# Three row buffers in the first expert pass, and expert weights copied by a GpSimd transfer in the tile loop

## The diff under test

In the first pass `b_xnw` gets three slots, each with a semaphore of its own, and `apply` of group g waits for the scatters of group g-3. The context buffer `b_ctxs` becomes a view of `b_yw`, which the first pass doesn't use. In the tile loop the copy of an expert's weights (639 KB) leaves ScalarE: GpSimd issues a transfer from SBUF to SBUF, three tiles ahead. TensorE's order of a tile becomes rows of t+1, rest of t, down of t-2 (before t-1), up of t, transpose back of t-2; ScalarE's and VectorE's orders follow it.

```diff
@@ -707,6 +707,7 @@
 
 
         with ExitStack() as st:
+            SLOTS = 3
             rows = [min(P, SH - j * P) for j in range(ST)]
             DOWN_PARTS = [(slice(0, ST - 1), P), (slice(ST - 1, ST), rows[ST - 1])]
             wsh = sb(st, "b_wsh", [P, 2, ST * P], F32R)
@@ -731,7 +732,7 @@
             one = sb(st, "b_one", [P, P], BF16)
             zeros = sb(st, "b_zeros", [P, TC * RW])
 
-            xnw = sb(st, "b_xnw", [P, 2, 2, GB, RW])
+            xnw = sb(st, "b_xnw", [P, SLOTS, 2, GB, RW])
             xh = sb(st, "b_xh", [P, 2, GT], F32R)
             xl = sb(st, "b_xl", [P, 2, GT], F32R)
             lgs = sb(st, "b_lgs", [P, GB, E])
@@ -754,7 +755,6 @@
             ew2 = sb(st, "b_ew2", [P, GB])
             hg = sb(st, "b_hg", [P, 2])
             wkv = sb(st, "b_wkv", [P, 2, D])
-            ctxs = sb(st, "b_ctxs", [M, 2, GB, D])
             cT = sb(st, "b_cT", [P, GB * M])
             kT = sb(st, "b_kT", [P, GB * M])
             vs = sb(st, "b_vs", [M, GB, D])
@@ -785,6 +785,7 @@
             xt = xnw[:, :, :, :, :].rearrange("p s c b d -> p (s c) b d")
             wt = sb(st, "b_wt", [P, 4, TC])
             yw = sb(st, "b_yw", [P, 2, TC, D])
+            ctxs = yw[0:M, :, :, :]
 
             psG = [bank(st, f"b_psG{s}") for s in range(2)]
             psU = [bank(st, f"b_psU{s}") for s in range(2)]
@@ -835,7 +836,7 @@
             idx_ready = sem("b_rows_ready")
             wstep = sem("b_weight_step")
             w_ready = sem("b_weights_ready")
-            scattered = [sem("b_scattered_even"), sem("b_scattered_odd")]
+            scattered = [sem(f"b_scattered{s}") for s in range(SLOTS)]
             g_done = sem("b_gate_done")
             u_done = sem("b_up_done")
             sg_ready = sem("b_silu_ready")
@@ -852,7 +853,7 @@
             padded = sem("b_pads_zeroed")
 
             t_loaded = [sem(f"b_tile_loaded{i}") for i in range(4)]
-            t_weights = sem("b_tile_experts")
+            t_weights = [sem(f"b_tile_experts{i}") for i in range(4)]
             t_stored = [sem("b_tile_stored_even"), sem("b_tile_stored_odd")]
             tx_done = sem("b_tile_xT_done")
             txh = sem("b_tile_xh")
@@ -947,8 +948,8 @@
                     sp.dma_start(xs[SPARE:SPARE + TT, :].rearrange("(p c) d -> p (c d)", c=TC), zeros[:, :])\
                       .then_inc(padded, 16)
                     sp.wait_ge(padded, 16 * (E + 1))
-                    for s in range(2):
-                        sp.wait_ge(scattered[s], 16 * 2 * GB * (NG // 2))
+                    for s in range(SLOTS):
+                        sp.wait_ge(scattered[s], 16 * 2 * GB * len(range(s, NG, SLOTS)))
                     sp.wait_ge(xT_done, NG)
                     sp.wait_ge(k_stored, 16 * NG)
                     sp.wait_ge(v_stored, 16 * NG)
@@ -979,7 +980,7 @@
                         if g >= 1:
                             pe.wait_ge(k_ready, g)
                         for b in range(GB):
-                            i = pe.transpose(psT[:, b * P:(b + 1) * P], xnw[:, g % 2, 0, b, 0:D], ident[:, :])
+                            i = pe.transpose(psT[:, b * P:(b + 1) * P], xnw[:, g % SLOTS, 0, b, 0:D], ident[:, :])
                         i.then_inc(xT_done, 1)
 
                     def logits(g):
@@ -1125,9 +1126,6 @@
                         return pe.matmul(ps, wh3, xh[:, s, :], start=False, stop=True)
 
                     def tile_up(t, i):
-                        pe.wait_ge(t_weights, t + 1)
-                        pe.wait_ge(txh, t + 1)
-                        pe.wait_ge(txl, t + 1)
                         if later(t, 1):
                             pe.wait_ge(tsa, t)
                         three(psG[0][:, :], 0, P, i).then_inc(tg_done, 1)
@@ -1135,7 +1133,10 @@
                             pe.wait_ge(tha, t)
                         three(psU[0][:, :], U0, U0 + P, i).then_inc(tu_done, 1)
 
-                    def tile_rest(t, i):
+                    def tile_rest(t, q, i):
+                        pe.wait_ge(t_weights[i], 16 * (q + 1))
+                        pe.wait_ge(txh, t + 1)
+                        pe.wait_ge(txl, t + 1)
                         if later(t, 1):
                             pe.wait_ge(tsb, t)
                             pe.wait_ge(thb, t)
@@ -1175,14 +1176,15 @@
                             t = 4 * q + i
                             if exists(t + 1):
                                 tile_x(t + 1, q if i < 3 else q + 1, (i + 1) % 4)
+                            tile_rest(t, q, i)
+                            if later(t, 2):
+                                tile_down(t - 2, (i + 2) % 4)
                             tile_up(t, i)
-                            tile_rest(t, i)
                             if later(t, 2):
                                 tile_yT(t - 2)
-                            if later(t, 1):
-                                tile_down(t - 1, (i + 3) % 4)
 
                     over_tiles(pe, body)
+                    tile_down(TILES - 2, 2)
                     tile_yT(TILES - 2)
                     tile_down(TILES - 1, 3)
                     tile_yT(TILES - 1)
@@ -1193,15 +1195,15 @@
                         return X[:, g * GB + b, :]
 
                     def apply(g):
-                        s = g % 2
-                        if g >= 2:
-                            act.wait_ge(scattered[s], 16 * 2 * GB * (g // 2))
-                        lean_apply(act, g, s, lambda b: x_of(g, b), lambda b: xnw[:, s, 0, b, 0:D], ln, lnB)
+                        s = g % SLOTS
+                        if g >= SLOTS:
+                            act.wait_ge(scattered[s], 16 * 2 * GB * (g // SLOTS))
+                        lean_apply(act, g, g % 2, lambda b: x_of(g, b), lambda b: xnw[:, s, 0, b, 0:D], ln, lnB)
 
                     def copy_rows(g):
 
                         act.wait_ge(normed, g + 1)
-                        act.activation(xnw[:, g % 2, 1, :, 0:D], xnw[:, g % 2, 0, :, 0:D], ACT.Copy).then_inc(xc_ready, 1)
+                        act.activation(xnw[:, g % SLOTS, 1, :, 0:D], xnw[:, g % SLOTS, 0, :, 0:D], ACT.Copy).then_inc(xc_ready, 1)
 
                     def second_weight(g):
 
@@ -1325,16 +1327,8 @@
                     def tile_xh(t, i):
                         act.wait_ge(tx_done, t + 1)
                         if later(t, 2):
-                            act.wait_ge(tv_done, t - 1)
+                            act.wait_ge(tu_done, t - 1)
                         act.activation(xh[:, i % 2, :], psT[:, :], ACT.Copy).then_inc(txh, 1)
-
-                    def tile_experts(t, i):
-
-                        if later(t, 4):
-                            act.wait_ge(tdn, t - 3)
-                        e = act.value_load(exp_i[0:1, bass.ds(t, 1)], min_val=0, max_val=E - 1)
-                        act.activation(wc[:, i, :], we[:, bass.ds(e, 1), :].rearrange("p a c -> p (a c)").bitcast(F32),
-                                       ACT.Copy).then_inc(t_weights, 1)
 
                     def tile_silu(t):
                         act.wait_ge(tg_done, t + 1)
@@ -1356,6 +1350,8 @@
 
                     def tile_upper_rest(t, i):
                         act.wait_ge(thb, t + 1)
+                        if later(t, 2):
+                            act.wait_ge(tdn, t - 1)
                         act.activation(hx[0:R0, i % 2, :], hf[0:R0, 2, :], ACT.Copy).then_inc(thhb, 1)
 
                     def tile_y(t):
@@ -1367,9 +1363,6 @@
                     act.wait_ge(u_done, ST * NG)
                     act.wait_ge(yb_done, NG)
                     act.wait_ge(hx_zero, 1)
-                    act.wait_ge(eup_l, E)
-                    act.wait_ge(table_ready, 1)
-                    tile_experts(0, 0)
                     tile_xh(0, 0)
 
                     def body(q):
@@ -1377,16 +1370,16 @@
                             t = 4 * q + i
                             if exists(t + 1):
                                 tile_xh(t + 1, (i + 1) % 4)
+                            if later(t, 1):
+                                tile_upper(t - 1, (i + 3) % 4)
+                            tile_silu_rest(t)
                             if later(t, 2):
                                 tile_y(t - 2)
                             tile_silu(t)
-                            if exists(t + 1):
-                                tile_experts(t + 1, (i + 1) % 4)
-                            tile_upper(t, i)
-                            tile_silu_rest(t)
                             tile_upper_rest(t, i)
 
                     over_tiles(act, body)
+                    tile_upper(TILES - 1, 3)
                     tile_y(TILES - 2)
                     tile_y(TILES - 1)
 
@@ -1424,7 +1417,7 @@
                             pool.indirect_dma_start(
                                 out=xs, out_offset=bass.IndirectOffsetOnAxis(
                                     ap=slots[:, c, g * GB + b:g * GB + b + 1], axis=0),
```

(30 more changed lines are left out.)

## The program it belongs to

```python
logits = xf @ gate_w.T
topw, topi = jax.lax.top_k(softmax(logits), 2)        # 8 experts, 2 for each token
hg, hu = xf @ wg[e], xf @ wu[e]                       # expert width 176
eo = (silu(hg) * hu) @ wd[e]
y = sum over e of wdense[:, e] * eo[e]
shared = (silu(xf @ swg) * (xf @ swu)) @ swd          # shared width 352
x = x + tanh(g_ffn[0]) * (y + shared)
```

## Where the time went without the edit

| | |
|---|---|
| median of 3 runs | 1265.04 us (1260.3 to 1265.55) |
| the profiled execution | 1264.63 us, its span 1262.9 us |
| mean granted TensorE clock | 0.917 of full speed |
| busy: TensorE, VectorE, ScalarE, GpSimd | 1028.4, 936.8, 826.2, 573.0 us |
| first pass (first to last `apply`) | 119 to 343 us |
| tile loop (first to last up projection) | 382 to 576 us |

### Its profile

The page is one execution under the profiler, slowest core; times in us unless marked ns, Lnnn a source line. Parts: engine busy times, 40 slices in busy tenths (PEclk is TensorE's granted clock), DMA queues, the critical chain, the costliest instruction groups (busy, mean ns, idle before and its releaser), DMA issues. The chain is left out here.

```text
span 1262.9 us, 23071 instructions
## 1 busy us (share of the span) xinstructions
PE 1028.4 (81%) x6273; PEld 758.5 (60%) x6273; DVE 936.8 (74%) x3077; ACT 826.2 (65%) x1743; POOL 573.0 (45%) x645
## 2 busy tenths in 40 slices
PE   5885777778758888886279999999999937999997
PEld 3664666666636666664156666666676725776765
DVE  4995676766565776675688989999899636888885
ACT  3664665545537888884257777777777537888885
POOL 2212656656542222223657888888886241011110
PEclk9996887878769999998589999999999978999999
DMA  3456322222142333332212122122121000000000
GB/s 104 132 136 137 106 71 65 66 66 72 62 143 75 101 105 104 108 100 66 42 30 43 33 36 42 32 36 42 33 35 21 1 1 1 26 18 25 17 25 26
DMA packets 123946, 75.23 MB, mean 60 GB/s; under 512 B 63960, under 2 KB 106752, under 8 KB 123856
## 3 DMA queue, kind: packets, MB, share of 16 engines
q1 hardware_dynamic: 115664, 57.31, 17.6%
q0 software_dynamic: 8192, 16.86, 4.6%
HBM read 43.57 MB, written 30.56 MB: 59 GB/s over the span
## 5 line engine op out<-in xcount | busy, mean ns | idle before, releaser
L1424 POOL DMA_INDIRECT routed_rows<-b_xnw,b_slots x128 | 128.0, 1000 | 96.1 <-DVE b_slots L1516 40.5
L2319 POOL DMA_INDIRECT c_yr<-routed_out,homes x128 | 133.9, 1046 | 40.9 <-issue 38.3
L1446 POOL TENSOR_TENSOR b_hl<-b_hf,b_hh 128x512 fp32r<-128x512 f32 x40 | 51.6, 1291 | 162.2 <-ACT b_hh L1355 162.2
L321 ACT ACTIVATE c_n<-c_y,c_ln_shift,c_ln_rstd 128x128 f32<-128x128 f32 x192 | 79.1, 488 | 46.7 <-POOL c_ln_shift L314 46.7
L312 POOL TENSOR_TENSOR c_ln_rstd<-c_ln_vareps,half_neg 128x4 f32<-128x4 f32 x64 | 67.3, 1052 | 49.6 <-DVE c_ln_vareps L305 49.0
L2761 PE MATMUL d_psH<-d_wkh,d_xl 128*128 128x512 f32 x192 | 88.7, 462 | 0.0
L267 POOL TENSOR_TENSOR lnD_vareps<-lnD_var,eps_tile 128x4 f32<-128x4 f32 x16 | 5.9, 367 | 160.1 <-DVE lnD_var L257 160.1
L2763 PE MATMUL d_psH<-d_wkh,d_xh 128*128 128x512 f32 x192 | 76.5, 398 | 0.0
L2762 PE MATMUL d_psH<-d_wkl,d_xh 128*128 128x512 f32 x192 | 76.3, 398 | 0.0
L1704 DVE TENSOR_TENSOR b_hf<-b_psG,b_sg 48x512 f32<-48x512 f32 x40 | 27.7, 693 | 56.8 <-ACT b_sg L1349 56.8
L2823 ACT ACTIVATE d_hz<-d_sl,d_big,d_hsc 128x512 f32<-128x512 f32 x64 | 51.9, 811 | 26.4 <-DVE d_hsc L2943 26.4
(11 more groups left out here) (397 smaller groups left out, 3420.9 us busy)
## 6 DMA issues: line engine op xcount, KB each, us to landing
b_xnw<-routed_rows SPq DMA_DIRECT2D x40, 258.0 KB, 2.7
routed_out<-b_yw SPq DMA_DIRECT2D x40, 256.0 KB, 2.0
X<-in_x SPq DMA_DIRECT2D x16, 256.0 KB, 3.0
out_x<-X SPq DMA_DIRECT2D x16, 256.0 KB, 2.3
ctxs<-in_ctx SPq DMA_DIRECT2D x16, 154.0 KB
mski<-in_mask_BxS_if SPq DMA_DIRECT2D x16, 154.0 KB, 4.0
ctxv<-in_ctx SPq DMA_DIRECT2D x16, 154.0 KB
b_ctxs<-in_ctx SPq DMA_DIRECT2D x16, 154.0 KB
```

The costliest lines, as they stand in the source:

```text
L321: i = act.activation(dst(b), src(b), ACT.Identity, bias=shift_t[:, slot, b:b + 1], scale=rstd_t[:, slot, b:b + 1])
L1424: pool.indirect_dma_start(out=xs, out_offset=bass.IndirectOffsetOnAxis(ap=slots[:, c, g * GB + b:g * GB + b + 1], axis=0), in_=xnw[:, g % ...
L2319: pool.indirect_dma_start(out=yr[:, g % 2, c, b, :], out_offset=None, in_=ys, in_offset=bass.IndirectOffsetOnAxis(ap=homes[:, c, g * GB + ...
```

## Timing with the edit

The kernel now needs 6.2% less time.

| | before | after |
|---|---|---|
| median | 1265.3 us (1260.3 to 1268.62, 4 runs) | 1184.08 us (1182.25 to 1186.89, 4 runs) |
| profiled span | 1262.9 us | 1182.7 us |
| mean granted TensorE clock | 0.917 | 0.942 |

The ratio is 0.9375 (95% interval 0.934 to 0.941): 81 us faster. The forecast was 1210 us with 1188 as its lower end; the sign was right and the size of both terms too small.

What follows compares the result with a forecast made beforehand. The prediction took GpSimd's issuing, plus an allowance, to bound the first pass and TensorE the tile loop. From 1265 us it took off 32 and 23 us for 1210 us, within 1188 to 1236.

Steps and rivals of the forecast that it cites:

- the sign: Whole kernel: faster by over 0.5% at chance 0.89, within 0.5% at 0.04, slower at 0.07.
- both terms: First pass 2.1 x 15 = 32 us saved; tile loop 0.58 x 40 = 23 us saved.
- the landing wait goes and GpSimd's issuing is left at 11.6 us a group: First pass: a third slot ends the apply's wait for scatters, leaving GpSimd's issuing, 15.0 - 3.4 = 11.6 us a group.
- The step that failed in the first pass: First pass: norm work of group g still stands behind four scatters of g-2, so 12.9 us a group was taken.
- TensorE stood beside the floor in the forecast: First pass: behind GpSimd's issuing comes TensorE with 44.5 / 3.8 = 11.7 us a group at a clock of 0.82.
- The step that failed in the tile loop: Tile loop: 1.24 us a tile off ScalarE leaves it 2.8, so TensorE sets the pace; 23 us saved.
- The pace that TensorE sets: Tile loop: TensorE, busy 4.3 us a tile before, sets 4.4 us a tile near full clock, for 4.98.
- The strongest way to slower: Tile loop: 639 KB in proportion to 258 KB in 2.7 us, one after another: 6.7 us a tile, 1301 us; slower 0.07.
- The share of the DMA engines: Tile loop: 262 GB/s at 4.4 us a tile would be a share of 0.82, which just fits.
- The forecast's traffic of 1153 KB: Tile loop: the weight transfers raise the traffic from 514 to 1153 KB a tile.

## Review

### Why the time fell by 81 us where 55 were forecast

**The main cause.** Two losses went away, each on a stage of its own. In the first pass a buffer slot held back the next group until scatters had landed; with the third slot GpSimd issues with no pause but the 0.3 us ahead of each scatter, and a group takes 11.6 us for 14.8, 48 us in all. With two slots again and all else of the change kept the kernel took 1233.6 us for 1184.1, and the last apply started 49.5 us later (343.9 us for 294.4). In the tile loop a tile takes 4.18 us for 4.98, 31 us in all, and three quarters of that is the new order, which takes two waits for VectorE out of ScalarE's sequence: with the old order and the new transfer a tile takes 4.81 us, with the new order and the old copy 4.38. (The runs with a part of the change undone were made on a chip where the kernel before took 1260.5 us, not 1265.3.)

**The forecast that the landing wait goes and GpSimd's issuing is left at 11.6 us a group** was right: a group takes 11.6 us, in which GpSimd works or pauses for its next issue 129.1 of 130 us, and one more GpSimd instruction of 1.05 us in each group made the kernel 20 us slower.

**The step that failed in the first pass** was the allowance on top of that floor, 12.9 us for 11.6. Its reason was that the norm work of group g stands behind four scatters of g-2, so that a loop over two groups would still cost time. The order is so, and the apply does wait for the norm work, up to 2.0 us a group, but nothing of that comes back to GpSimd as a wait, so it costs nothing. TensorE stood beside the floor in the forecast, counted at 11.7 us a group at a clock of 0.82. That clock belonged to the waits, and with two slots put back it was 0.84 again in the stretch where three slots have 1.00: TensorE stood idle for up to 7.4 us in a pair of groups, 5.5 on average. The lines of TensorE in time, of the kernel before, show it: a product of 512 columns shows 0.40 us, then TensorE waits 5.56 us, and products of 512 columns show 0.63 us after it:

```profile
294.12 0.40 PE L1040 MATMUL b_psY<-b_hh,b_dsh 128*128 128x512 f32 x1
300.07 1.11 PE L982 MATMUL b_psT<-ident,b_xnw 128*128 128x128 f32 x4 [5.56 <-ACT b_xnw L321]
300.84 0.78 PE L1038 MATMUL b_psY<-b_hl,b_dsh 96*128 96x512 f32 x1
301.41 0.63 PE L1039 MATMUL b_psY<-b_hh,b_dsl 96*128 96x512 f32 x1
```

With these waits gone the granted clock is 1.00, its upper level of 2.4 GHz, and TensorE's busy time a group falls from 102.8 / 130 x 14.8 = 11.7 to 112.6 / 130 x 11.6 = 10.0 us. The allowance of 1.3 us in 15 groups is the 16 us between the 32 forecast and the 48 measured.

**The step that failed in the tile loop** was the reason for its gain, though the sum had the right sign. The forecast said that the copy's 1.24 us off ScalarE lets TensorE set the pace. Its sum left out ScalarE's waits: of 80 us of the tile loop before, ScalarE worked 66.7 and waited 13.3 for VectorE, which is all of it, so ScalarE's sequence with its waits set the pace and not its work alone. Taken off in the old order the copy gives 0.17 us a tile (4.81 us), because it stood where ScalarE would wait 0.81 us for VectorE's product of the same tile, and the two waits and the work again fill the 80 us. The forecast also had the down projection find its operands ready by the new order, but gave that no term of its own. In one tile's sequence of the old order ScalarE waited twice on a round trip: silu, VectorE's product, upper part; then the same for the rest. The new order puts the upper part of t-1 and the rest's silu ahead of the silu of t, so each product is made while ScalarE has other work, and neither wait shows in the steady part of the new order's traces. With the order alone and the copy kept on ScalarE a tile takes 4.38 us and the kernel 1190.5.

**The pace that TensorE sets was mis-sized**, 4.4 us for 4.18 (4.15 in the steady part, from one silu at 422.93 us to the next at 427.08, with no idle time on TensorE). The forecast took TensorE's busy time in the trace, 88.4 of 102 us or 4.3 us a tile, as its work. That share was not work alone: in the steady part the same products and transposes fill 69.93 of 80 us before, 4.35 us a tile, and all 80 us after, 4.15 us a tile. The first product behind transposes shows 0.48 us and the next follows 0.31 us later, where others show 0.39 to 0.40 us and start 0.23 us apart. Before, two sets of transposes stand apart in a tile and a third product between them shows 0.45 us; after, they stand together and there is one such product. The same stretch of both kernels:

```profile
458.05 0.66 PE L1164 MATMUL b_psB<-ident,b_ysb 128*128 128x128 f32 x4 [0.61 <-ACT b_ysb L1365]
458.47 0.48 PE L1153 MATMUL b_psY<-b_hl,b_wc 128*128 128x512 f32 x1
458.78 0.39 PE L1154 MATMUL b_psY<-b_hx,b_wc 112*128 112x512 f32 x1
459.01 0.40 PE L1155 MATMUL b_psY<-b_hh,b_wc 128*128 128x512 f32 x1
```

```profile
423.44 0.60 PE L1165 MATMUL b_psB<-ident,b_ysb 128*128 128x128 f32 x4
423.87 0.60 PE L1118 MATMUL b_psT<-ident,b_xnw 128*128 128x128 f32 x4
424.23 0.48 PE L1124 MATMUL b_psG<-b_xl,b_wc 128*112 128x512 f32 x1
424.54 0.39 PE L1125 MATMUL b_psG<-b_xh,b_wc 128*112 128x512 f32 x1
```

The Trainium skill, Perfetto Trace Analysis, section Identifying the Most-Contended Engine, says that matmul busy share is not a good measure of how close TensorE is to its limit, because pipelined instructions look smaller in the trace. This trace agrees: the products in the full pipeline are the shorter ones, and the busy share put the floor at 4.3 us a tile where it is 4.15. This term is 31 us measured for 23 forecast.

**The strongest way to slower, transfers in proportion to bytes and one behind another**, didn't come: it put 6.7 us on a tile for 258 KB in 2.7 us, and 624 KB land in 4.0 us beside the rows' load and the store of the results. The Trainium skill, DMA: Bandwidth & Descriptors, section Anatomy of one DMA — SWDGE (gpsimd) path, fits such a transfer as 2.0 us and the bytes over 436 GB/s, which by estimate would be 3.5 us for 639 thousand bytes. The trace's 4.0 us is near that and above it; with the old order of the tile loop and the same transfers it was 3.2 us, below it, at a DMA share of 0.71. The share of the DMA engines was forecast at 0.82 at 4.4 us a tile and is 0.88 at the faster pace. (The forecast's traffic of 1153 KB added the profile's 514 KB of 1024 bytes to 639 thousand bytes; it is 1165 thousand bytes, which changes little.) No wait of TensorE for weights shows in the steady tile loop.

The two misses, 16 us and 8 us, are 24 of the 26 us between forecast and result.

### What to carry to other kernels

When the wait for a buffer went here, the stage fell to the floor of the engine that issues. An allowance on top of such a floor needs a chain that is longer than it: add it up, and count TensorE at the clock that it will have without the waits, not at the clock of the stage with them. An instruction's duration on a busy engine is worth what the engine's own sequence shrinks by: look at the wait that will open in its place. Where an in-order engine waits twice in one tile for another engine's answer, look first at putting other work between the two halves of each round trip: here that gave 0.60 us a tile, and taking a 1.24 us copy off the engine gave 0.17.

### What the runs showed of the hardware

- The DMA engines carried 280 GB/s at a share of 0.88 in the tile loop, and TensorE stayed busy all 96 of 96 us. Rows fetched in 2.7 us at a share of 0.30 took 3.9 us there, and no wait of TensorE for them shows in those 96 us. It is not the share alone: with the old order and the same transfers, at a share of 0.71, the rows still took 2.7 us and the weights 3.2 instead of 4.0. There GpSimd issued the weights 2.1 us after the rows' load (428.01 and 425.88 us), in the changed kernel 0.5 us before it (423.45 and 423.97 us). That the two transfers meet in time is the likely reason; no run tests it.
- A transfer of 624 KB shows 0.55 us on GpSimd's sequence, in the changed kernel with up to 0.6 us of idle time before it for which the profile shows no wait (none in the old order). An indirect scatter of 128 rows shows 0.96 us and a gap of 0.30 before it.
